# Token tiles loaded as two column halves each, and two mask pieces queued ahead of the last two tiles

**Profile.** One profiled execution on the slowest core, in us unless ns is written; L12 is line 12 of the kernel. 1 busy time (PEld: TensorE's weight loads), 2 busy tenths in 40 slices (PEclk: granted clock), 3 DMA queues, 4 the chain that ended last, 5 costly groups with the idle time before them and its releaser, 6 DMA issues.

```text
span 2104.2 us, 27934 instructions; the slowest of 8 cores (2076.1 to 2104.2 us)
## 1 busy us (share of the span) xinstructions
PE 1948.0 (93%) x10562; PEld 1018.1 (48%) x10562; DVE 760.8 (36%) x1537; ACT 535.0 (25%) x1401; POOL 81.0 (4%) x154
## 2 busy tenths in 40 slices
PE   0679799999999999789999998999999999999896
PEld 0557686444444444344564444444446444444342
DVE  6546334423134258656065365100005132101055
ACT  0213122111111133433412345221110111111144
POOL 2000000000000000000000000000000000000000
PEclk9889899999999999899999999999999999999998
DMA  9993998755498757885758886545414898749786
GB/s 153 170 171 63 154 153 141 143 97 100 83 152 148 165 170 217 226 181 132 181 117 203 209 217 178 125 98 102 83 40 128 212 236 242 177 83 206 175 266 229
DMA packets 84084, 332.89 MB, mean 158 GB/s; under 512 B 9456, under 2 KB 44272, under 8 KB 63600
## 3 DMA queue, kind: packets, MB, share of 16 engines
q0 software_dynamic: 21600, 167.47, 48.2%
q1 hardware_dynamic: 23184, 132.16, 18.9%
q10 hardware_dynamic: 39168, 31.47, 4.8%
HBM read 416.74 MB, written 81.79 MB: 237 GB/s over the span
## 4 chain that ended last, share of the span: by engine, by line
PE 70%; DMA 16%; DVE 7%; ACT 3%; issue 2%; another core or an unknown queue 1%; DVEq 0%; ACTq 0%; POOL 0%; SPq 0%; POOLq 0%
PE ps L759 65%; DMA misc<-x 8%; DMA stga<-evs 3%; PE ps L736 3%; PE ps L771 2%; DMA ring<-bw 2%; DVE xT L1100 2%; DVE bst L1104 2%; DMA misc<-wt 1%; DVE misc L1096 1%; DMA ring<-wtn 1%; PE ps L723 1%; ACT ps L883 1%; ACT evs L881 1%; ACT junk L810 1%
## 5 line engine op out<-in xcount | busy, mean ns | idle before, releaser
L759 PE MATMUL ps<-ring,xT 128*128 128x512 bf16 (+1 forms) x8064 | 1627.4, 362 | 46.0 <-ACT ps L883 20.8
L759 PEld LDWEIGHTS ps<-ring,xT 128*128 128x128 bf16 x8064 | 795.3, 99 | 847.1 <-issue 67.7
L881 ACT ACTIVATE evs<-ps 128x512 bf16<-128x512 f32 (+1 forms) x272 | 148.2, 545 | 1147.8 <-PE ps L759 513.3
L759 PE MATMUL ps<-misc,xT 128*128 128x257 bf16 (+1 forms) x1024 | 175.2, 331 | 22.1 <-DMA xT<-xp 11.6
L939 DVE TENSOR_REDUCE msum<-reg 128x2 f32<-128x2048 bf16 x52 | 118.3, 2284 | 109.7 <-DMA reg<-mk 109.7
L883 ACT ACTIVATE ps<-ps 128x512 f32<-128x512 f32 (+1 forms) x288 | 155.9, 541 | 0.0
L964 DVE TENSOR_SCALAR ring<-ring,bm 128x512 bf16<-128x512 bf16 (+1 forms) x264 | 74.1, 358 | 219.1 <-DMA ring<-wtw 197.0
L759 PEld LDWEIGHTS ps<-misc,xT 128*128 128x128 bf16 x1024 | 101.7, 100 | 91.9 <-issue 22.9
L1130 DVE COPY sst<-ps 128x28 f32<-128x28 f32 x16 | 3.0, 185 | 319.8 <-PE ps L736 319.8
L810 ACT ACTIVATE junk<-misc,sst 128x1024 bf16<-128x1024 f32 x64 | 73.5, 1148 | 171.7 <-DMA misc<-x 149.3
L1200 DVE TENSOR_SCALAR misc<-xT,sst 128x2048 f32<-128x2048 bf16 x16 | 20.5, 1283 | 266.3 <-DMA y<-misc 266.0
(11 more groups left out here) (107 smaller groups left out, 621.5 us busy)
## 6 DMA issues: line engine op xcount, KB each, us to landing
ring<-bw POOLq DMA_DIRECT2D x29, 2048.0 KB, 16.9
misc<-x SPq DMA_DIRECT2D x64, 512.0 KB, 10.1
ring<-wtw POOLq DMA_DIRECT2D x15, 2048.0 KB, 20.4
reg<-mk POOLq DMA_DIRECT2D x56, 512.0 KB, 7.6
y<-misc SPq DMA_DIRECT2D x24, 1024.0 KB, 11.4
xT<-xp POOLq DMA_DIRECT2D x16, 1024.0 KB, 82.1
xT<-stga SPq DMA_DIRECT2D x16, 1024.0 KB, 9.6
x1s<-xT SPq DMA_DIRECT2D x16, 1024.0 KB, 12.1
```

The source lines that it names most:

```text
L759: ins = pe.matmul(b[:, 0:ow], lhsT(t, k), w[:, (k - k0) * sw:(k - k0) * sw + ow], start=(k == 0), stop=(k == KC - 1 and not low))
L881: sc.activation(out, p, AF.Copy, accum_out=acol[:, col:col + 1])
```

**Timings so far.**

| what | value |
| --- | --- |
| time, median of 3 runs | 2099.17 us (2097.83 to 2111.33) |
| profiled execution: its own time / span of its slowest core (core 1) | 2105.78 / 2104.2 us |
| spans of the eight cores | 2076.1 to 2104.2 us |
| TensorE matmul busy, whole span | 1948.0 us (93%) |
| TensorE busy in 100:120, 120:140, 140:160, 160:180 us | 17.17, 15.58, 13.17, 17.55 us of 20 |
| granted TensorE clock in the same four stretches | 0.98, 0.76, 0.84, 0.99 |
| TensorE busy in 200:240 us | 24.45 us of 40 |
| busy share of the DMA engines in 120:140, 140:160, 160:180, 180:200 us | 1.03, 1.01, 0.42, 0.07 |
| token tile, 128 x 4096 | 16 transfers of 1024 KB written |
| mask piece | 64 transfers of 512 KB written |

**Task.**

```python
x = L0_attn_data                                   # (1, 16384, 4096) float32
# attention stand-in: a linear layer whose weight is masked in 32 x 32 blocks
block_mask = mask.reshape(nb, 32, kb, 32).astype(jnp.float32).sum(axis=(1, 3)) > 0
elem_mask  = jnp.repeat(jnp.repeat(block_mask, 32, axis=0), 32, axis=1)
attn = lambda z: jnp.einsum('bsk,nk->bsn', z, weight * elem_mask)
x = x + layernorm(attn(layernorm(x)))
# second layer: a 4096 x 4096 matrix plus top-2 of 28 rank-8 adapters
x = x + layernorm(lora_moe(layernorm(x), base_W, gate_W, lora_A, lora_B))
```

**Change tried.** Each token tile is loaded by two transfers, one for each half of its columns, and TensorE waits for both. Mask pieces 8 and 9 are issued ahead of tiles 14 and 15 instead of behind them. ScalarE's sums of pieces 8, 9, 10 and 11 stand behind other results: behind `14.0`, `15.0`, `13.1` and `15.1`, where pieces 8 and 9 stood behind `15.0`, and 10 and 11 behind the two results after it.

```diff
             def token_rows(t):
                 if 8 <= t < 12:
                     wait_mask(g, 2 * (t - 8) + 1)
-                g.dma_start(slot(t), xp_ap[t * 128:(t + 1) * 128, :]
-                            ).then_inc(s_x[t], 16)
+                for h in range(2):
+                    z = slice(2048 * h, 2048 * (h + 1))
+                    g.dma_start(slot(t)[:, z], xp_ap[t * 128:(t + 1) * 128, z]
+                                ).then_inc(s_x[t], 16)
...
-            for t in range(2, NT):
+            for t in range(2, NT - 2):
                 token_rows(t)
-            mask_of(8, 4)
+            mask_of(8, 2)
+            token_rows(NT - 2)
+            token_rows(NT - 1)
+            mask_of(10, 2)
             columns(2)
...
-                    pe.wait_ge(s_x[t], 16)
+                    pe.wait_ge(s_x[t], 32)
...
-            after = {1: [6, 7], CNT.mm_of["a", 0, 15]: [8, 9],
-                     CNT.mm_of["a", 0, 15] + 1: [10], CNT.mm_of["a", 0, 15] + 2: [11]}
+            after = {1: [6, 7], CNT.mm_of["a", 0, 14]: [8], CNT.mm_of["a", 0, 15]: [9],
+                     CNT.mm_of["a", NW, 13]: [10], CNT.mm_of["a", NW, 15]: [11]}
```

**Outcome.** The edit saved 0.84% of the run time.

| | before | after |
| --- | --- | --- |
| time, median of the runs on the same chip | 2107.44 us (7 runs) | 2086.87 us (7 runs) |
| ratio of after to before | | 0.9916, 95% interval 0.9889 to 0.9943 |
| profiled execution: span of its slowest core | 2104.2 us (core 1) | 2085.3 us (core 4) |
| profiled execution: mean span of the eight cores | 2095.6 us | 2070.8 us |
| start of job 2 (`0.2`), mean of the eight cores | 228.8 us | 205.9 us |

The ratio is that of the mean times of the undisturbed executions; one on either side, in which the cores of one die ran at a lower clock, is left out of it, though not of the medians. The change takes 0.84% off, some 18 us (0.0084 x 2107); the two medians differ by 20.6 us.

The account below looks back on a forecast made before the run. It took TensorE to be held up by ScalarE, and ScalarE by its stores, in the token phase. Saved waits and clock 25, earlier weights 2, less 2 for mask pieces and loads, gave 25 us: 2074 us, range 2064 to 2091.

Parts of the forecast that it names:

- served packet for packet: DMA queues in the token phase: loads and stores alternate by packet, 1335 each, tile packets about 7.2 KB, store packets about 0.5 KB.
- eight such turns: Stores in the token phase: each store waits for eight tile packets on each DMA engine.
- one result per 6.15 us: ScalarE's four staging slots, token phase: 24.6 us a store gives this pace, while TensorE makes a result in about 3.6 us.
- about 3.1 us a store: Token phase after the change: halving the tile's rows halves the 6.15 us, below TensorE's pace, so evictions stop waiting.
- 25 us were forecast: Whole kernel: 25 us of eviction waits and lower clock saved, plus 2 for earlier weights, minus 2 for mask pieces and loads.
- The likeliest case: Whole kernel: faster by over 1%, chance 0.63; within 1% had 0.33, slower by over 1% had 0.04.
- mostly fit: Tiles 14 and 15: two mask pieces (1 MB, about 6 us) mostly fit spare DMA time from 165 us; 2 us taken off.
- as the prediction reckoned (65 us): TensorE from `3.1` to `12.1`: nine undisturbed pairs at about 7.2 us take 65 us, against 89.5 us before.
- The other term: Third block's weights: issued after one ScalarE sum behind `15.0` instead of two, some 2 us sooner.
- the gain reaches the end: From `0.2` on: TensorE is nearly always busy, so the whole 25 us shift should reach the kernel's end.

**Why the prediction was right, and where its sum was off.**

- The main cause: **the tiles' packets are half as long, so ScalarE's stores no longer hold up its evictions.** The prediction said that the loads and the stores are served packet for packet, that a store needs eight such turns on each engine, and that four staging slots at 24.6 us a store gave one result per 6.15 us to a TensorE that makes one in 3.6 us. In the main this held. In the kernel before, 69.3 of the 71.4 us from 95 to 166 us in the chain that ended last were stores on their way; ScalarE's next eviction waited for them, VectorE for the eviction, and TensorE, at the small matmul for a tile's mean, for VectorE. With halves a store lands in 9.1 us, ScalarE's wait for staging slots goes from 61.2 to 8.0 us, and TensorE runs without a gap from 107 to 161 us. Halves alone, without the new order, gave a ratio of 0.9897 and started job 2, the third block, at 205.9 us, just as the whole change; the new order alone gave 0.9977 and 226.4 us (228.8 us before). Cutting the tiles by partitions, with as many transfers but whole rows, left the stores at 20.2 us and gave 0.9967. So it is the packet's length, not the order and not the number of transfers. The arithmetic fits to some 5%: in the trace a 64 KB store is 144 packets, the rows and 16 very short ones (six stores from 180 to 205 us: 864 packets, 96 of them under 512 B), nine and not eight for each of 16 engines; 1335 packets of loads in 60 us are one per 0.72 us on an engine, nine turns are 6.5 us, and 24.6 / 4 is 6.15 us. With halves the prediction had about 3.1 us a store; by the same count (2469 packets of loads) it is an estimated 3.5 us, only just below TensorE's 3.6 us.

- The Trainium skill, page "DMA: Bandwidth & Descriptors", section "Queues, rings and completion order", has each DMA engine take turns between queues at packet boundaries, with some 9 to 17 descriptors drained in a typical packet. The turns agree with the trace: from 100 to 160 us of the kernel before either queue had 1335 packets. The size of a turn does not: by the page's typical figure the nine packets of a store on an engine would go in one turn (an estimate), where the trace, which counts a row as a packet, has loads and stores one for one even in a single microsecond (22 and 22 from 130 to 131 us), and the stores' pace is that of nine turns.

- The size: 25 us were forecast, and the ratio says about 18 us (12 to 23 by its interval; the medians differ by 20.6 us). The measured median of 2086.87 us lies in the range of 2064 to 2091 us, but well above the 2074 us given. Of these 12.9 us, 8.3 us are no error of the mechanism: the sum started from the median of three runs before, 2099.17 us, and the seven runs have 2107.44. The likeliest case was put beyond 1%, and the change is 0.84% faster (0.57 to 1.11% by the interval). The start of job 2 moved by 22.9 us in the mean of the cores.

- The step that was mis-sized: that the two mask pieces queued ahead of tiles 14 and 15 "mostly fit" into the DMA's spare time, and cost 2 us. They do not fit. The spare time lay behind the tiles, and TensorE, no longer held up, has caught up with the loads when tile 14 is due: it waits on all eight cores, 2.9 to 5.7 us. On core 1 it is 3.6 us, on the slowest core 5.2 us, and the 32 matmuls behind the wait run there in 5.4 and 6.5 us in place of 3.7, so that the cost is 5 and 8 us on these two. In the mean of the eight cores `12.1`, the result behind `15.0`, starts at 178.3 us, and at 173.6 us with the halves alone, where no core has such a wait: 4.7 us, not 2. With the halves alone the nine pairs of results from `3.1` to `12.1` take 64.6 us on core 1, as the prediction reckoned (65 us).

- The other term, that the weights go out 2 us sooner after `15.0`, was too small in turn: what lies between that eviction and job 2 shrank from 32.4 us with halves alone to 26.5 us on core 1. Of this, 2.5 us are the sum spared, as forecast; 3.4 us are weights that land sooner behind an earlier mask piece, which the forecast left out. The two errors nearly cancel on the core that the prediction was read from, where job 2 came 25.5 us sooner: that this is the 25 us forecast is luck. On the slowest core of the changed kernel job 2 starts only 20.5 us sooner than on the slowest one before: over the eight cores it started within 1.9 us before and starts within 7.9 us now, within 2.4 us with halves alone, and the metric goes by the slowest core. The new order gives back in late tiles what it gains in early weights, and 0.9916 for the whole change and 0.9897 for the halves alone cannot be told apart by their intervals.

- That the gain reaches the end held: from job 2 to the end the slowest core takes 1874.8 us before and 1876.4 us after, and the mean of the eight cores is 1866.8 and 1864.9 us.

**What to carry to other kernels.**

When an engine waits for its own small stores while large loads keep the DMA engines full, compare the packet counts of the two queues. Here they were equal in every kernel with whole rows, the length of the loads' packets set the pace of the stores, and cutting the loads along their rows, not across partitions, gave the time back. Cut only until the store keeps up with its producer: halves did it here, and with quarters the tiles came later and took back about half of what job 2's start had gained. And when a wait goes away, look at what stood in its shadow: a load order that had slack before (tile 14) may have none after.

**What the runs showed of the hardware.**

- A 64 KB store of 512-byte rows landed in 24.6 us beside loads with 8 KB packets and in 9.1 us beside 4 KB packets, but in 8.3 us beside 2 KB packets; with the load queue nearly idle, at 180 to 205 us of the kernel before, it took 1.6 us.
- Short packets cost the loads: with 2 KB packets the first 100 us of core 1 carried 14.96 MB on the loads' queue, 6% less than the 15.88 MB with 4 KB at a like share of the DMA engines' time (99.5 and 98.0%). In the mean of the eight cores it is 15.11 MB with 2 KB packets, 15.81 with the change, 15.53 with the halves alone and 15.80 before: 3 to 4% less with 2 KB, and no clear loss from 8 to 4 KB. GpSimd stood idle for 88.4 us between the 64 tile transfers of 2 KB packets, with no cause in the trace, and the last went out at 135.3 us; the 32 with halves were all out at 75.6 us.
- The Trainium skill, page "DMA: Bandwidth & Descriptors", section "Rules for kernel authors", advises against two transfers to disjoint halves of the partitions. The runs agree in that the cut by partitions gained next to nothing over whole tiles in the same order (0.9967 and 0.9977, intervals that overlap); the cut along the rows, alone, was worth 1%.
